# Four chained cross-attention layers on one core: the first slot's scores and exponentials made by query

## Chip, core and metric

One core of a Trainium2 chip runs the whole program. The metric is the device time in microseconds; three runs of the kernel before gave a median of 640.25 us (639.57 to 642.29). One more execution was profiled.

## What is computed

Four cross-attention layers follow one another on x (4 batches, 256 queries, 160 channels, 20 heads of 8) over one context (4 batches, 256 keys, 256 channels). Every layer adds a residual. The first layer, cut to what matters:

```
q = heads(x @ W_q); k_t = heads(text @ W_k); v_t = heads(text @ W_v)       # text: keys 0..251
probs_t = softmax(q k_t^T * 8**-0.5)
text_out = probs_t @ v_t
qsem = l2norm(probs_t @ text)                       # 256 channels a head
sem = qsem @ l2norm(ip).T                           # ip: keys 252..255
probs_ip = softmax(q k_ip^T * 8**-0.5 + 0.5 * sem) * spatial_mask
x = (text_out + probs_ip @ v_ip) @ W_out + b_out + x
```

The other layers are alike, with two or four separate softmaxes over parts of the keys; the product of probabilities and text, 256 columns wide for each head, exists in the first layer alone.

## The kernel before

A **slot** is one batch of one layer: slots 0 to 3 are layer 0, 16 slots in all. A slot has 20 steps, one for each head. Each engine runs its own hand-written order of the steps, and semaphores tie them together; negative slots (-3, -2, -1) are the filling, in which slots 0 to 2 are prepared.

For each slot the queries and keys are projected (`Q` and `K`, L827 and L848, into bank 5 or 6), split into three bf16 parts (high and middle on ScalarE, L1028; the remainder on VectorE, L1412; the low part on GpSimd, L1585), stored to HBM by SyncE's queue and read back as stacks `qstack` and `kstack` of 48 rows, in which one bf16 matmul gives a score in nearly full precision. These scores are made twice. First by query (L725, `score_for_max`): a **unit** is two heads by 128 queries, `bank` 128x512; VectorE takes the negated row maxima (L1275) and copies the image scores (L1279). A **quad** is four heads, four units. The maxima are split too (L1467 to L1475, `split_maxima`), turned by TensorE (`M`, L908), copied by ScalarE, stored and read back as six more rows of `qstack`. Then by key (L741, `score_for_exp`, 54 rows): the maximum is subtracted within the matmul, and ScalarE's Exp (L1048) writes `probs`, keys on the partitions, one 128x512 bank for each head. From four steps later the text product reads them (L819, eight matmul instructions for each head, 128x269 fp32), ScalarE squares it for the norm (L1081) and VectorE copies its last 13 columns (L1313). Three banks serve this product, so it waits for the copies.

What sets the order: `score_units(s, h)` says which units a step has, from a table FIRST_QUADS for slots -2 to 0 (there the kernel works ahead: by the end of slot 0 it has the units of 13 quads), and PLACES says at which step of a slot each helper operation ("hop") stands: K, Q, V (value projection, L883), VIP, VW, NORM, M. A slot's K and Q are made three slots ahead. In a step TensorE issues the pair's scores by key (even steps), the step's units, the text product, then its hops. ScalarE's input loads are issued by its own queue in program order, as are SyncE's stores and reads, each of which waits for its semaphore with everything behind it.

Of the kernel before, what the change touches and what calls it, by code (L numbers as in the profile page):

```python
# [104 lines left out]
FIRST_QUADS = {-2: [[], [], [0], [1], [2]], -1: [[3], [], [], [], []], 0: [[4, 5], [6, 7], [8, 9], [10], [11, 12]]}  # L105


def score_units(s, h):


    j, u = divmod(h, 4)
    quads = FIRST_QUADS[s][j] if s in FIRST_QUADS else [s * QUADS + j + 8] if s > 0 else []
    if h % 2 < len(quads):
        a, k = divmod(quads[h % 2], QUADS)
        return [(a, k, u - u % 2 + i) for i in range(2)] if a < SLOTS else []
    return []


def max_groups(a):

    return [(0, 2), (2, QUADS)] if a == 0 else [(0, QUADS)]
# [11 lines left out]
def group_index(a, g):  # L133

    return a + g + (len(max_groups(0)) - 1 if a else 0)
# [20 lines left out]
def values_step(s):  # L156
# [24 lines left out]
SPLIT_FIRST = {-2: [(15, 0, 0)], -1: [], 0: [(3, 0, 1), (11, 1, 0)]}  # L181
# [10 lines left out]
def regime(s):  # L192


    if s < 0:
        return "filling" if s < -1 else "before"
    if s <= B:
        if s == 0:
            return "first"
# [16 lines left out]
def hops(s):  # L216
# [5 lines left out]
    if ahead is not None:  # L222
        keys["K"] = [("K", ahead)]
        keys["Q"] = [("Q", ahead)]
# [10 lines left out]
    if s == -1:  # L235
        keys["NORM"] = [("NORM", 0)]
        keys["VIP"] = [("VIP", 0)]
    if s == 0:
        keys["VW"] = [("VW", 0), ("VW", 1)]
        keys["VIP"] = [("VIP", 1)]  # L240
# [5 lines left out]
    if s == -2:  # L246
        keys["M"] = [("M", 0, 0)]
        keys["V"] = [("V", 0, 0)]
    if s == 0:
        keys["M"] = [("M", 0, 1), ("M", 1, 0)]  # L250
# [17 lines left out]
FIRST, LAST = -3, SLOTS  # L268
# [19 lines left out]
def score_banks(s):  # L288

    return [2, 3, 4] if s < 0 else [2, 3] if s < B else [2, 3, 7]  # L290
# [15 lines left out]
class Plan:  # L306


    def __init__(self):
# [14 lines left out]
        self.unit, self.group_units, last, n = {}, {}, {}, 0  # L324
        for s in range(FIRST, LAST + 1):
            for h in range(H):
                for unit in score_units(s, h):
                    banks = score_banks(s)
                    bank = banks[n % len(banks)]
                    self.unit[unit] = (n, bank, last.get(bank))  # L330
                    last[bank] = n
                    n += 1
        for a in range(SLOTS):
# [31 lines left out]
def program(nc, t):  # L365
    plan = Plan()
    with ExitStack() as ctx:
# [41 lines left out]
        vals_mid = sb("vals_mid", [P, 2, KT, H, 32])  # L409
        vals = [vals_wide[:, :, :, :, 0:32], vals_mid[:], vals_wide[:]]  # L410
# [28 lines left out]
        steered = sb("steered", [P, 2, KT * S])  # L439
# [1264 lines left out]
```

## Time and profile before

| | |
|---|---|
| median of three runs | 640.25 us |
| profiled execution | 643.69 us, span 641.9 us |
| TensorE (PE) busy | 557.0 us, 87% |
| VectorE (DVE) / ScalarE (ACT) / GpSimd (POOL) busy | 390.3 / 385.7 / 153.4 us |
| mean granted clock of TensorE | 0.91 |
| first score by key, first text product, first score by key of slot 1 | 52.3, 64.5, 111.1 us |

The page's slices show where the span is not alike (one digit for 16 us, tenths; PEclk is the granted share of TensorE's 2.4 GHz):

```profile
PE   8277999989999999997787978888899899888884
PEclk9555899999999999997776789899988999999997
DMA  4967410440171031003114041423533425310100
```

Read them from the left. The second to fourth slice (16 to 64 us) are the filling: TensorE is partly idle and its clock is at half. From the fifth to the eighteenth slice, the four slots of layer 0, it is full and at full clock. After 290 us come the layers without the text product.

### The profile page before, as it was taken

The page shows a single profiled execution, that of the slowest core. Times are in us where ns is not written, and L with a number is a line of the kernel's source. Part 1 is how long each engine was busy: PE and PEld are TensorE (multiplying, and loading weights), DVE is VectorE, ACT ScalarE, POOL GpSimd, SP SyncE. Part 2 cuts the span into 40 slices and gives each one's busy share as a digit, 9 for nine tenths or more (in the row PEclk, how much of TensorE's full clock was granted, in tenths as well). Part 3 has the DMA queues.
Part 4 walks back from the last instruction along what each step waited for, and adds up shares of the span by engine and source line. Part 5 has one row for each costly group of instructions (what it writes and reads, how often), then busy time and mean ns, then how long its engine had stood idle before and what let it go on. Part 6 is the DMA issues. An engine that isn't in the chain of part 4 may idle for free.

```text
span 641.9 us, 12259 instructions
## 1 busy us (share of the span) xinstructions
PE 557.0 (87%) x4084; PEld 363.5 (57%) x4084; DVE 390.3 (61%) x1588; ACT 385.7 (60%) x963; POOL 153.4 (24%) x259
## 2 busy tenths in 40 slices
PE   8277999989999999997787978888899899888884
PEld 4134776767777777774454545455565565554442
DVE  1365556544455455428765899987867878768121
ACT  2123556676577567655845677786756665656661
POOL 6101100200110010004334475751411211112021
PEclk9555899999999999997776789899988999999997
DMA  4967410440171031003114041423533425310100
GB/s 136 239 113 178 114 56 23 122 98 8 32 200 51 3 86 42 9 16 85 29 39 92 10 119 34 105 65 77 131 71 71 110 71 106 77 29 0 28 11 10
DMA packets 61201, 46.45 MB, mean 72 GB/s; under 512 B 4281, under 2 KB 59641, under 8 KB 61141
## 3 DMA queue, kind: packets, MB, share of 16 engines
q1 hardware_dynamic: 58469, 43.62, 28.7%
q10 hardware_dynamic: 2672, 2.05, 1.3%
q8 instruction: 34, 0.56, 0.4%
q14 instruction: 26, 0.21, 0.1%
HBM read 28.05 MB, written 17.61 MB: 71 GB/s over the span
## 4 chain that ended last, share of the span: by engine, by line
PE 62%; DVE 19%; ACT 9%; issue 4%; DMA 3%; POOL 2%; SPq 0%; DVEq 0%; POOLq 0%; ACTq 0%
PE bank L819 21%; PE bank L827 8%; DVE negmax L1275 8%; PE bank L741 6%; PE bank L848 5%; PE bank L789 5%; PE bank L883 4%; PE bank L725 4%; ACT probs L1048 4%; PE bank L796 3%; DVE bank L1302 2%; DVE bank L1290 2%; DMA qstack<-q_dram 2%; DVE rest L1412 2%; PE bank L919 1%
## 5 line engine op out<-in xcount | busy, mean ns | idle before, releaser
L1275 DVE TENSOR_REDUCE negmax<-bank 128x2 f32<-128x154 f32 (+5 forms) x640 | 202.2, 369 | 19.2 <-PE bank L725 18.3
L1048 ACT ACTIVATE probs<-bank 128x512 f32<-128x512 f32 x280 | 153.8, 596 | 50.8 <-PE bank L741 34.5
L819 PE MATMUL bank<-early_late,probs 128*128 128x269 f32 x640 | 164.4, 402 | 3.8 <-DVE parts_out L1313 3.6
L819 PEld LDWEIGHTS bank<-early_late,probs 128*128 128x128 f32 x640 | 117.8, 191 | 36.2 <-issue 9.5
L1081 ACT ACTIVATE bank<-bank 128x256 f32<-128x256 f32 x160 | 59.4, 371 | 65.0 <-PE bank L819 63.8
L741 PE MATMUL bank<-qstack,kstack 54*128 54x256 bf16 (+1 forms) x640 | 66.1, 285 | 32.8 <-ACT probs L1048 13.0
L725 PE MATMUL bank<-kstack,qstack 48*128 48x256 bf16 x640 | 68.3, 291 | 16.0 <-DMA qstack<-q_dram 10.0
L1313 DVE COPY parts_out<-bank 128x13 f32<-128x13 f32 x160 | 26.0, 169 | 70.6 <-ACT bank L1081 70.0
L741 PEld LDWEIGHTS bank<-qstack,kstack 54*128 54x128 bf16 (+1 forms) x640 | 20.0, 95 | 85.5 <-ACT probs L1048 44.6
L1598 POOL TENSOR_TENSOR steered<-steered,semk 128x512 f32<-128x512 f32 x40 | 51.2, 1281 | 57.9 <-ACT steered L1028 57.9
L1576 POOL TENSOR_TENSOR early_late<-vals_wide,colscale 128x26 f32<-128x26 f32 x80 | 17.1, 236 | 174.2 <-PE bank L819 173.2
L1290 DVE CUSTOM_DVE_ANT_0 bank<-bank,semq 128x179 f32<-128x179 f32 x160 | 51.4, 362 | 0.0
L796 PE MATMUL bank<-probs,vals_mid 128*32 128x256 f32 x640 | 49.0, 429 | 0.0
L725 PEld LDWEIGHTS bank<-kstack,qstack 48*128 48x128 bf16 x640 | 33.4, 100 | 24.4 <-issue 14.0
L848 PE MATMUL bank<-ctxT,wk 128*80 128x77 f32 (+4 forms) x320 | 45.4, 289 | 1.8 <-DVE rest L1412 1.2
L1028 ACT ACTIVATE early_late<-bank 128x256 f32<-128x256 f32 (+1 forms) x60 | 27.4, 457 | 30.6 <-PE bank L789 17.8
L848 PEld LDWEIGHTS bank<-ctxT,wk 128*80 128x80 f32 x320 | 35.9, 166 | 11.9 <-issue 6.6
L827 PE MATMUL bank<-attnT,wo 80*80 80x256 f32 x128 | 36.5, 417 | 1.7 <-ACT wT L1028 0.7
L1302 DVE TENSOR_TENSOR bank<-bank,semk 128x512 f32<-128x512 f32 x40 | 27.8, 695 | 16.7 <-PE bank L741 16.5
L1585 POOL TENSOR_TENSOR ksplit<-rest,ksplit 80x512 bf16<-80x512 f32 x16 | 18.5, 1157 | 80.8 <-ACT ksplit L1028 80.8
L1417 DVE SCALAR_TENSOR_TENSOR xT<-bank,bo,xT 80x256 f32<-80x256 f32 x32 | 13.9, 475 | 38.5 <-PE bank L827 27.3
L827 PE MATMUL bank<-xT,wq 80*80 80x256 f32 x128 | 34.0, 405 | 2.5 <-DVE xT L1417 1.2
(117 smaller groups left out, 708.9 us busy)
## 6 DMA issues: line engine op xcount, KB each, us to landing
kstack<-k_dram SPq DMA_DIRECT2D x32, 240.0 KB
qstack<-q_dram SPq DMA_DIRECT2D x32, 240.0 KB, 4.7
k_dram<-ksplit SPq DMA_DIRECT2D x16, 240.0 KB, 3.7
q_dram<-qsplit SPq DMA_DIRECT2D x16, 240.0 KB, 2.3
k_dram<-ksplit SPq DMA_DIRECT2D x16, 160.0 KB, 2.9
q_dram<-qsplit SPq DMA_DIRECT2D x16, 160.0 KB, 2.0
early_late<-in_text SPq DMA_DIRECT2D x4, 512.0 KB
early_late<-in_text SPq DMA_DIRECT2D x4, 496.0 KB
```

The lines of the kernel that those rows point to most:

```text
L725: return mm(out[:, i * T:(i + 1) * T], qstack[r0:r0 + ROWS, batch(a), 2 * j + i, qt * P:(qt + 1) * P], kstack[r0:r0 + ROWS, batch(a), 2 * ...
L741: return mm(bank[plan.st[s * H + h][0]][:, c * S:(c + 1) * S], kstack[r0:r0 + rows, batch(s), h // 2, c * P:(c + 1) * P], qstack[r0:r0 + r ...
L796: ins = mm(bank[4][i * rows:(i + 1) * rows, 0:S], buf[:, s % 2, part, h, :], probs[:, (s * H + h) % 8, part, :], start=(part == 0), stop=( ...
L819: ins = mm(out[:, 0:E + COLS], probs[:, n % 8, c, qt * P:(qt + 1) * P], text[:, batch(s) % 2, n % RING, c, 0:E + COLS], start=(c == 0), st ...
L827: ins = mm(out[0:HALF, half * cols:(half + 1) * cols], w[:, k, half * HALF:(half + 1) * HALF], src[:, k, :], start=(k == 0), stop=(k == 1 ...
L848: ins = mm(out[0:HALF, part * T + a:part * T + z], wk[l][:, g, e, part * HALF:(part + 1) * HALF], ctxT[:, e, b * T + a:b * T + z], start=( ...
L1048: nc.scalar.activation(probs[:, n % 8].rearrange("p c q -> p (c q)"), source, ACT.Exp, scale=SCALE).then_inc(probs_ready, 1)
L1081: nc.scalar.activation(y, y, ACT.Square, accum_out=norm2[:, s % 2, qt, h:h + 1]).then_inc(y_squared, 1)
L1275: return nc.vector.tensor_reduce(dst[:, :, g:z], src[:, :, lo:hi].rearrange("p s (g k) -> p s g k", g=z - g), AX.X, ALU.max, negate=True)
L1290: ins = nc.vector.tensor_tensor_reduce(out=x, in0=x, in1=semq[:, a % 2, qt * T + lo:(qt + 1) * T], scale=-1.0, scalar=3.0e38, op0=ALU.add, ...
L1302: tt(scores, scores, semk[:, s % 3], ALU.add).then_inc(st_steered[0], 1)
L1598: tt(scores, scores, semk[:, s % 3], ALU.add).then_inc(st_steered[1], 1)
```

## The change

- **Filling.** It has one slot (FIRST = -1) instead of three. Only K and Q of slot 0, NORM and V of slot 0 are made in it; K and Q of slots 1, 2 and 3 move into slot 0 (steps 1, 6, 15 and 3, 9, 18), VIP of batches 0 and 1 and VW too. The order by hand of slots 0 and 1 is new (`first_units`).
- **Quads 0 and 1 of slot 0 from the projections.** `mask_keys` (VectorE) writes the keys of a quad from the projection's bank four times, each with the other heads zeroed (`kmask`, 80 x 1024 for a quad); ScalarE copies the queries whole (`qfull`). `score_direct` then makes a unit with one fp32 matmul of 80 rows, 128 x 512 out, with no split, store or stack. Quads 2 to 4 go by the stacks as before.
- **Exponentials of slot 0 by query.** `row_maxima`: VectorE's maximum over 252 keys, the copy of the image scores, and the scaled maximum. `exponentials_by_row`: for each unit ScalarE makes two Exp of 128x252 with the row maximum as bias into `rows`. `rows_turned`: TensorE transposes them, eight fp32 128x128 for each pair of heads, into the banks where the scores by key stood, and ScalarE copies them to `probs`. Slot 0's second scores (L741) and its two M groups are gone; slot 1's maxima now go in two groups.
- **Queues.** ScalarE issues all its input loads at the start, 18 of them; VectorE's copies of the image keys are replaced by a load. Sqrt and Exp of NORM come first on ScalarE. SyncE loads the text first and works through slots 0 to 3 in a straight order. The zeroing of `vals_mid` moves to step 12 of slot 0 on GpSimd.

The core of the diff:

```diff
+    for j in range(DIRECT):
+        table[-1][4 + 4 * j] = own[j][:2]
+        table[-1][5 + 4 * j] = own[j][2:]
+    for j in range(DIRECT, QUADS):
+        for step, units in enumerate((own[j][:1], own[j][1:2], own[j][2:])):
+            table[0][4 * j - 4 + step] = units
+    for h, count in ((8, 1), (9, 1), (11, 2), (12, 1), (13, 1), (15, 2), (16, 2), (17, 2), (18, 2), (19, 2)):
+        table[0][h] = table[0][h] + [second.pop(0) for _ in range(count)]
+    for h in range(2):
+        table[1][h] = [second.pop(0) for _ in range(2)]
+    for h in range(2, 12):
+        table[1][h] = [third.pop(0) for _ in range(2)]
+    for h in (12, 13, 14, 16, 17, 18):
+        table[1][h] = [fourth.pop(0) for _ in range(2)]
...
-    "filling": dict(K=[1], Q=[3], V=[13], M=[16]),
-    "before": dict(K=[1], Q=[5], NORM=[7], VIP=[7]),
-    "first": dict(K=[2], VW=[6, 10], VIP=[8], V=[11], M=[4, 13], Q=[18]),
+    "filling": dict(K=[1], Q=[3], NORM=[0], V=[7]),
+    "first": dict(K=[1, 6, 15], Q=[3, 9, 18], VIP=[8, 11], VW=[10, 14], V=[12], M=[17]),
...
-FIRST, LAST = -3, SLOTS
+FIRST, LAST = -1, SLOTS
...
+            def score_direct(j, u):
+                qt, half = heads_of(u)
+                return mm(bank[plan.unit[(0, j, u)][1]][:], qfull[:, half, qt * P:(qt + 1) * P], kmask[:, j, half],
+                          start=True, stop=True)
...
+            def rows_turned(h):
+                if h == 0:
+                    pe.wait_ge(loaded_const, 16 * CONSTANTS)
+                pe.wait_ge(rows_ready, row_units(h // 4, 3))
+                for i in range(2):
+                    last = plan.st[h + i][1]
+                    if last is not None:
+                        scores_left(pe, last)
+                    out = bank[plan.st[h + i][0]]
+                    for c in range(KT):
+                        for qt in range(QT):
+                            ins = nc.tensor.transpose(out[:, c * S + qt * P:c * S + (qt + 1) * P],
+                                                      rows[:, h // 4 % 2, qt, h % 4 + i, c * P:(c + 1) * P], ident[:])
+                    ins.then_inc(st_full, 1)
...
             pe.wait_ge(warm_zeroed, 1)
-            for _ in range(3):
-                mm(bank[0][:], probs[:, 0, 0, 0:P], probs[:, 0].rearrange("p c q -> p (c q)"), start=True, stop=True)
+            warm(2)
...
+                    if (s, h) == (FIRST, 0):
+                        warm(1)
...
+                dst = probs[:, n % 8].rearrange("p c q -> p (c q)")
+                if s == 0:
+                    copy(dst, source).then_inc(probs_ready, 1)
+                    return
...
+            def exponentials_by_row(j, u):
+                qt, half = heads_of(u)
+                source = bank[plan.unit[(0, j, u)][1]]
+                act.wait_ge(rowmax_ready, row_units(j, u))
+                if j >= 2:
+                    act.wait_ge(st_full, st_count(0, 4 * (j - 2) + 3))
+                text_keys = SEGS[0][0][1]
+                for i in range(2):
+                    h = half + 2 * i
+                    ins = nc.scalar.activation(rows[:, j % 2, qt, h, 0:text_keys], source[:, i * T:i * T + text_keys],
+                                               ACT.Exp, bias=row_bias(qt, 4 * j + h), scale=SCALE)
+                ins.then_inc(rows_ready, 1)
...
+                    if key == ("K", 0):
+                        act.wait_ge(keys_masked, 1)
+                    if key == ("Q", 0):
+                        copy(qfull[:].rearrange("p h q -> p (h q)"), src[0:HALF]).then_inc(direct_ready, 1)
...
+                mark(nc.vector.tensor_reduce(raw, src[:, :, 0:SEGS[0][0][1]], AX.X, ALU.max, negate=True), "row")
+                nc.vector.tensor_copy(s_ip[:, 0, qt].rearrange("p (s e) n -> p s e n", e=2)[:, 2 * j:2 * j + 2, half, :],
+                                      src[:, :, T - NIP0:T]).then_inc(s_free, 1)
+                marked("row")
+                ts(negmax[:, 0, qt, 2 * H + h0:2 * H + h0 + 3:2], raw, SCALE, None, ALU.mult).then_inc(rowmax_ready, 1)
...
+            def mask_keys(j, src):
+                k = src[0:HALF].rearrange("p (e t) -> p e t", e=2).unsqueeze(2).broadcast_to([HALF, 2, 2, T])
+                heads = headmask[:, 2 * j:2 * j + 2].unsqueeze(1).unsqueeze(3).broadcast_to([HALF, 2, 2, T])
+                return tt(kmask[:, j].rearrange("p e (s t) -> p e s t", s=2), k, heads, ALU.mult)
```

Counted out, the new table has 8 units in the filling, 28 in slot 0 (12 own, 16 of slot 1) and 36 in slot 1; before, the first six quads (24 units) stood ahead of the first text product, 28 units behind it in slot 0, and 20 in slot 1.

## Rows read from the trace of the kernel before

**Rows 1.** Windows, all engines: us, then busy (instructions) of each, PEclk, DMA share, GB/s.

```profile
17.10:64.50 47.40, 27.83 (x126) 16.39 (x126) 25.30 (x98) 12.20 (x22) 5.44 (x8) 0.50 0.82 176
64.50:111.10 46.60, 46.08 (x254) 33.57 (x252) 27.60 (x122) 25.99 (x88) 4.25 (x15) 0.96 0.25 64
111.10:165.30 54.20, 52.35 (x295) 39.48 (x294) 27.41 (x125) 36.01 (x117) 6.89 (x24) 1.00 0.28 69
```

**Rows 2.** Chain that ended last, first 64 us: start, us, what.

```profile
14.85 1.16 POOL qsplit L1585
...
18.39 7.62 DMA qstack<-q_dram
```

**Rows 3.** Timeline of TensorE, first 17 us: start, us, what, count.

```profile
1.45 5.49 PE L983 MATMUL bank<-probs 128*128 128x512 f32 x6 [1.45 <-DVE probs L1477]
7.56 2.43 PE L848 MATMUL bank<-ctxT,wk 128*80 128x252 f32 x16 [0.62 <-DMA ctxT<-in_ctxT]
9.85 1.93 PE L827 MATMUL bank<-xT,wq 80*80 80x256 f32 x8
```

**Rows 4.** Timeline of TensorE, the rest of the filling and the first text product.

```profile
29.81 2.71 PE L883 MATMUL bank<-wv_keys,ctxT 128*128 128x176 f32 x8
...
38.57 4.59 PE L848 MATMUL bank<-ctxT,wk 128*80 128x252 f32 x16
...
43.63 3.70 PE L827 MATMUL bank<-xT,wq 80*80 80x256 f32 x8
...
64.50 3.95 PE L819 MATMUL bank<-early_late,probs 128*128 128x269 f32 x8
```

**Rows 5.** Timeline of ScalarE and its queue (ACTq): load issues, a table load.

```profile
1.19 0.69 ACTq L560 DMA_DIRECT2D xT<-in_xT  x1
...
14.14 0.36 ACTq L1197 DMA_DIRECT2D segmask<-in_segmask  x1
...
17.48 0.45 ACTq L1199 DMA_DIRECT2D wvip<-in_wvip  x1
...
49.37 1.28 ACT L1098 ACT_TABLE_LOAD   x1
```

**Rows 6.** Timeline of VectorE: a remainder, and the maxima of one unit.

```profile
10.73 0.69 DVE L1412 TENSOR_TENSOR rest<-bank,ksplit 80x512 f32<-80x512 f32 x1 [9.33 <-ACT ksplit L1028]
...
26.85 0.74 DVE L1275 TENSOR_REDUCE negmax<-bank 128x2 f32<-128x504 f32 x2
```

**Rows 7.** DMA issues: count, KB each, median us to landing.

```profile
qstack<-q_dram SPq DMA_DIRECT2D x32, 240.0 KB, 4.7
```

**Rows 8.** Timeline of TensorE within slot 0, at full clock.

```profile
79.27 1.25 PE L935 MATMUL bank<-ip_keys,wvip 128*80 128x160 f32 x8
...
105.39 0.39 PE L741 MATMUL bank<-qstack,kstack 54*128 54x256 bf16 x4
105.62 0.38 PE L725 MATMUL bank<-kstack,qstack 48*128 48x256 bf16 x4
```

**Rows 9.** One line, L919, fp32 transposes: ns min/median/max, first and last start.

```profile
L919 PEld LDWEIGHTS bank<-ident,early_late x160: 137/141/231, 324.2 to 630.8; 128*128 128x128 f32 x160
L919 PE MATMUL bank<-ident,early_late x160: 270/273/472, 324.4 to 631.0; 128*128 128x128 f32 x160
```

**Rows 10.** Timeline of TensorE, 311 and 483 us: before a rise of the clock.

```profile
311.16 2.50 PE L883 MATMUL bank<-wv,ctxT 128*128 128x160 f32 x8
...
483.70 1.11 PE L919 MATMUL bank<-ident,early_late 128*128 128x128 f32 x4
```

**Rows 11.** Windows of TensorE alone: us, busy (instructions), PEclk, DMA share, GB/s.

```profile
310.65:314.07 3.42, 3.42 (x22) 0.50 0.02 5
314.07:317.50 3.43, 2.09 (x28) 1.00 0.00 0
...
481.30:484.74 3.44, 3.44 (x28) 0.50 0.29 79
484.80:488.00 3.20, 2.45 (x35) 1.00 0.37 102
```

More of the change, by code:

```diff
@@ L102, in t_rounds, with quad_units, first_units @@
     return [list(range(i, min(i + n, units))) for i in range(0, units, n)]
[L105 removed]
+DIRECT = 2
+def quad_units(a, j, order=(0, 1, 2, 3)):
+    return [(a, j, u) for u in order]
+def first_units():
+    own = [quad_units(0, j) for j in range(QUADS)]
+    second = [unit for j in range(QUADS) for unit in quad_units(1, j, (1, 0, 3, 2))]
+    third = [unit for j in range(QUADS) for unit in quad_units(2, j)]
+    fourth = [unit for j in range(3) for unit in quad_units(3, j)]
+    table = {-1: {h: [] for h in range(H)}, 0: {h: [] for h in range(H)}, 1: {h: [] for h in range(H)}}
+    for j in range(DIRECT):
[12 more added lines that the diff above has]
+        table[1][h] = [fourth.pop(0) for _ in range(2)]
+    return table
+FIRST_UNITS = first_units()
+LATER_QUADS = {}
 def score_units(s, h):
+    if s in FIRST_UNITS:
+        return FIRST_UNITS[s][h]
     j, u = divmod(h, 4)
[L112 removed]
+    quads = LATER_QUADS[s][j] if s in LATER_QUADS else [s * QUADS + j + 8] if s > 0 else []
     if h % 2 < len(quads):
@@ L195, in regime @@
     if s < 0:
-        return "filling" if s < -1 else "before"
+        return "filling"
     if s <= B:
-        if s == 0:
-            return "first"
+        if s < 2:
+            return ("first", "second")[s]
         return "text" if s < B else "after text"
@@ L221, in hops @@
     keys = {}
-    if ahead is not None:
-        keys["K"] = [("K", ahead)]
-        keys["Q"] = [("Q", ahead)]
+    made = [0] if s < 0 else [1, 2, 3] if s == 0 else [ahead] if ahead is not None else []
+    keys["K"] = [("K", x) for x in made]
+    keys["Q"] = [("Q", x) for x in made]
     if next2 is not None and layer(next2) == 1:
@@ L265 @@
 }
-FIRST, LAST = -3, SLOTS
+IMAGE["second"] = IMAGE["text"]
+FIRST, LAST = -1, SLOTS
 def hops_at(step):
@@ L758, in score_pair @@
                                 ins.then_inc(st_full, 1)
+                for unit in units:
+                    if unit[0] == 0 and unit[1] < DIRECT:
+                        score_direct(*unit[1:]).then_inc(s_full, 1)
+                units = [unit for unit in units if unit[0] or unit[1] >= DIRECT]
                 for k in range(2):
@@ L979, in hop, with warm @@
                 ins.then_inc(hop_full, 1)
+            def warm(count):
+                for _ in range(count):
+                    mm(bank[0][:], probs[:, 0, 0, 0:P], probs[:, 0].rearrange("p c q -> p (c q)"), start=True, stop=True)
             pe.wait_ge(warm_zeroed, 1)
-            for _ in range(3):
-                mm(bank[0][:], probs[:, 0, 0, 0:P], probs[:, 0].rearrange("p c q -> p (c q)"), start=True, stop=True)
+            warm(2)
             for s in range(FIRST, LAST + 1):
```

237 lines of the change are left out of this document (147 added, 90 removed).

## Prediction, made before the changed kernel had run

> **What bounds the kernel now.** I read the slices of the page first, then the windows by stage, then the chain of the first 64 us, then TensorE's timeline. Three stretches matter. Up to 64.5 us, where the first text product starts [rows 4], TensorE is busy 27.8 of the last 47.4 us and its clock is at half [rows 1]: the filling is bound by a chain, not by an engine. That chain runs through projection, split, store and stack. The last low part of slot 0 is made at 14.85, its stack lands at 26.0 (18.39 + 7.62) [rows 2], and behind it lie maxima, their turn and reload, and two more slots' projections at half clock (K 4.6 us, Q 3.7 us; the same rows at full clock are 2.4 and 1.9) [rows 3, 4]. From 64.5 to 111.1 (the rest of slot 0) TensorE is busy 46.1 of 46.6 us, in slot 1 52.4 of 54.2 [rows 1]: there every microsecond of TensorE work is a microsecond of time. VectorE (27.6 and 27.4) and ScalarE (26.0 and 36.0) have room. So the question is one subtraction: how much earlier the first text product starts, less the TensorE work that is now behind it.
>
> **When the text products start afterwards.**
> ScalarE first issues 18 loads. Eight small ones took from 14.14 to 17.93, 0.47 each, a wide one 0.69 [rows 5]. Eleven small and seven wide from 0.74 on: 0.74 + 5.2 + 4.6 = 10.5 us. Then two table loads at 1.28 [rows 5] with Sqrt between: 13.3; VectorE has finished NORM by 12.6. The projections themselves are ready earlier (the 1.45 warm-up, K from 7.56, Q from 9.85 [rows 3]), so the text load of 1 MB beside them has 3 us of cover; without the cover it costs what it delays them. `mask_keys` is 80x1024, and 80x512 took 0.69 [rows 6]: twice its streaming, 1.2, done at 13.9. Then on ScalarE the high part (0.6), on VectorE the remainder (0.7), on ScalarE the middle part and `qfull` (0.6 each): the first direct score can start at **16.5**.
> A direct unit is one fp32 matmul of 512 columns, two instructions. Six such instructions took 5.49 us at the start, 0.86 apart [rows 3]: 1.71 a unit at half clock, 0.87 at full. VectorE needs about 1.0 a unit (0.74 for the maxima now [rows 6]; copy and scaling, which waits for the maximum, some 0.3), ScalarE about 0.7 (estimate, from the 0.6 of a 512-column activation and a second start), and there are four banks, so at half clock TensorE sets the pace. Quad 0: 6.8 us, to 23.3. V, 2.7 at half clock [rows 4]: to 26.0.
> **The clock** decides the rest. It stayed at half through K and Q, 128*80 and 80*80, 8.7 us without a gap [rows 4], and I expect the same of 80-row direct scores. It rose at 314.07 after a full-array V of 2.5 us in a stretch without gaps [rows 10, 11]. V now stands between two quads without a gap, so I take a rise at about 27.4. Then quad 1: 1.4 us at half and 2.8 at full, to 30.2. Slot 0's steps 0 to 4: three turned pairs, K and Q of slot 1, one unit. The text has no transposes; those of later layers load their weights in 0.14 at full clock and stream beside it, 0.27 each with the tail [rows 9]: 0.14 each if the loads set the pace, as I take it, 1.1 a pair. They do overlap: four took 1.11 at half clock, tail included [rows 10], so a pair is under 2.2 even there. So 3.3 + 2.3 + 1.8 + 0.2 = 7.6, the first text product at **37.8**. Slot 0's own stack is wanted only there: its last part is ready at 19.7, and with 1.7 for the store, 1.2 for issues and 4.7 to 7.6 for the landing [rows 2, 7] it is in by 30.
>
> **What is gained ahead:** 64.5 - 37.8 = 26.7. The first eight text instructions took 3.95 at half clock [rows 4] against 1.9 at full; if the clock is up by then, 1.9 more.
>
> **What TensorE has more behind the first text product.**
> Eight pairs turned instead of scored: 1.1 against 0.23 (105.39 to 105.62 [rows 8]), 8 x 0.87 = 7.0.
> K of slots 2 and 3, 2.3 each at full clock (7.56 to 9.85 [rows 3]): 4.6; Q of slot 2: 1.8; Q of slot 3 was there already.
> VIP of slot 0: 1.2 [rows 8]. One M group less in slot 0, one more in slot 1: nothing.
> Units: 28 and 28 in slot 0; 36 instead of 20 in slot 1, eight pairs at 0.31 [rows 8]: 2.5; single units cost a little more each: 0.4.
> Sum 17.5, all of it exposed.
>
> **Waits that are new.** At step 8 of slot 0 TensorE wants the stack of slot 1. Its Q ends at 36.4, but ScalarE takes the middle part only at step 5, behind the squares of head 1 (about 43), the low part is ready at 44.3, store 2.2, issue 1.2, landing 4.7 [rows 7]: 52. TensorE arrives at 50.5: 1.5 us, between nothing and 4. Behind this waiting matmul stand that step's text product and VIP, and through them ScalarE. M of slot 1 stands at step 17 and is wanted 7.5 us later; copy, store and reload need some 6 (estimate: two DMAs and their issues, at most the 4.7 for one [rows 7]): nothing, up to 2. The row exponentials lie behind ScalarE's squares: 12 units x 0.7 = 8.4 us in slot 0. From step 4 to 15 ScalarE then has some 34 us of work in TensorE's 44, and each quad has a spare step of 2 us or more between its last unit and its turn. I put 1.5 us (0 to 5) for these hand-offs. VectorE in slot 1 gets 12 us more in 54, hidden. GpSimd's zeroing at step 12 holds the placing of values 2 us of a slack of two steps: nothing, else 2. The three image loads, the Sqrt moved to the start: counted above.
>
> **Sum.** -26.7 - 1.9 + 17.5 + 1.5 + 1.5 = **-8.1 us**. The profiled execution of 643.69 (span 641.9, 1.8 around it) would be 635.6. It lay 3.4 above the median; the difference carries over: **632.1** from 640.25.
>
> **One rule against the rows.** Four fp32 transposes, 1.1 us, stood in the last part of 481.3 to 484.7, a stretch at half clock after which it was full [rows 10, 11]. So transposes at least did not stop a rise. The Trainium skill (TensorE: Matmul & The Clock Gate, Part 4: PE-mode transpose) says that transposes do not count as TensorE activity. By that rule the clock would fall back between 30 and 38 us; that is the third rival.
>
> **Rivals.**
> 1. *The clock stays at half until the text product* (the slower side). V stood dense in the filling before too, with gaps around it, and nothing rose (17.1 to 64.5 is 0.50 throughout [rows 1, 4]). Then quad 1 is 6.8, three turned pairs at 0.23 a transpose [rows 9] 5.5, K 4.5, Q 3.6, unit 0.3: the text starts at 46.7, 8.9 later; the saving of 1.9 in it is gone, and a second such stretch may cost 1.5 more. 632.1 + 12.3 = **644.4**. It decides if no rise has come by the end of quad 1; it turns the sum at 8.1. For it: three quarters of the early work is 80 wide or high. Against: V is 128*128 and now has no gaps. Chance 0.15.
> 2. *Queues and hand-offs.* The stack of slot 1 lands like that of slot 0 before (7.6 instead of 4.7: 2.9) and ScalarE's squares wait for row exponentials (2 more): **637**. For: SyncE's queue takes K1, Q1, text, K2 in strict order. Against: its earlier transfers are fewer. Chance 0.18.
> 3. *The clock falls back over the transposes.* Turned pair 0.6 more, Q 1.8 more, another pair 0.6, the text's first stretch 1.9: about 5, **637**. Against it stand the rows at 484 us. Chance 0.08.
> 4. *The clock is still full at 16.5.* It was at half from 17.1 on, soon after the first slots' projections [rows 1, 3]. Then quad 0 is paced by VectorE at 1.0 a unit, V 1.4, quad 1 4: text at 33.6, **628**. Chance 0.06.
> 5. *It doesn't do what it says*: the first products still wait for stack or constants, as the loads are all in flight together (the DMA engines were already 0.82 busy in the filling [rows 1]): **640**. Chance 0.05.
> The forecast itself has 0.48.
>
> **Range and chances.** From 627 (case 4, less small waits) to 643.5, where most of rival 1 is left out. What this kernel's measurement can tell from no change is about 0.5%, 3.2 us: faster means under 637.0, slower over 643.5. Faster: nearly all of the forecast (0.44), half of rivals 2 and 3, case 4, together 0.64. Slower: two thirds of rival 1 and a little of the rest, 0.12. Same 0.24.
>
> **What would show it.** PE's timeline: direct scores from 16.5 at 0.86 an instruction; the clock's rise between 25 and 29; the first L819 row at 37.8, at 0.24 an instruction. Slot 1's first score by key at 100.5 (37.8 + 46.6 - 1.9 + 15.0 + 3.0). A wait for `qstack<-q_dram` at step 8. Slots 2 and 3 as before. Wrong if ScalarE's issues take longer than 10.5, if V leaves the clock at half, or if L1313 or row exponentials appear as releasers of TensorE in slots 0 and 1 for more than 5 us.

## The result, and the profile after

| | before | predicted | after |
|---|---|---|---|
| median, us | 640.6 (4 runs) | 632.1 (627.0 to 643.5) | 650.66 (4 runs) |
| ratio to before | | 0.987 | 1.0135 [1.0095, 1.0174] |
| profiled execution (span) | 643.69 (641.9) | 635.6 | 649.95 (647.9) |
| first text product | 64.50 | 37.8 | 40.05 |
| first score by key of slot 1 | 111.1 | 100.5 | 109.58 |
| of slot 2 | 165.3 | 157.2 | 169.05 |
| of slot 4 (layer 1 begins) | 288.9 | 280.8 | 292.69 |
| of slot 5 | 332.9 | 324.8 | 341.51 |

The kernel is slower, by 1.35%, and the predicted time and range are both wrong; none of the five rivals gives this time either. One of the four executions after took 1304.27 us, twice the others; the ratio leaves it out, and the other three lie between 647.72 and 651.38 with a median of 649.95. The filling gave what it should (24.5 us earlier); 23 of them were spent before slot 1 began, where 16 were allowed, and 7.6 more behind it. Profile to profile the change is +6.3 us where the sum said -8.1. Between the medians (640.6 and 649.95) it is 9.4; the rest is that the profiled run of before lay 3.1 above its median.

Page of after, slices (one digit for 16.2 us, tenths):

```profile
PE   5898789999999999995777878888899899888884
PEclk8599899999999999997777899899998999999997
DMA  8846213440072032001304132514524424210100
```

The half clock of the filling is gone but for the second slice. The fifth slice shows an 8 in both pages, for different reasons: before, the half clock of the filling lasted to 68.3 us; now the clock falls inside slot 0, at 70.6.

Windows of after: slot 0 from its first text product, and slot 1 (us, then busy and instructions of each engine, granted clock, DMA share, GB/s). They answer to the last two of [rows 1].

```profile
40.05:109.58 69.53, 59.75 (x330) 44.02 (x330) 31.20 (x125) 37.39 (x116) 9.82 (x19) 0.98 0.36 91
109.58:169.05 59.47, 56.91 (x327) 40.11 (x328) 40.18 (x181) 36.69 (x118) 7.18 (x24) 1.00 0.32 74
```

TensorE's busy time in slot 0 grew by 13.7 us (59.75 against 46.08), near the 13.1 of the sum (15.0 less the 1.9 saved by the clock); some 2 of it is work at half clock. But TensorE was idle 9.8 us, where before it was idle 0.5 and where I had allowed 3. **The miss in slot 0 is idle time, not added work.** What ended it, by the waits of TensorE between 40 and 112 us (total, times, longest):

```profile
PE bank L799 <- ACT shared L1175: 5.1, 4, 2.0
PE bank L925 <- ACT maxT L1138: 1.2, 1, 1.2
PE bank L799 <- DMA qstack<-q_dram: 0.8, 1, 0.8
```

L799 is the score by query (L725 before), L1175 the row exponential, a wait that the kernel before cannot have. Of the other lines of the kernel after, L793 is the direct score, L816 a turned pair, L917 the text product, L946 K, L925 Q, L981 V, L1032 VIP, L1042 VW and L1138 ScalarE's copies and splits; in the edited kernels below they are up to ten lines further on. The longest of TensorE's waits for row exponentials, on TensorE and then on ScalarE:

```profile
64.14 2.08 PE L917 MATMUL bank<-early_late,probs 128*128 128x269 f32 x8
66.65 1.28 PE L1042 MATMUL bank<-wo,vbT 80*80 80x160 f32 x8 [0.43 <-DVE rest L1572]
69.94 0.40 PE L799 MATMUL bank<-kstack,qstack 48*128 48x256 bf16 x4 [2.00 <-ACT shared L1175]
70.26 3.66 PE L917 MATMUL bank<-early_late,probs 128*128 128x269 f32 x8
```

```profile
66.54 0.19 ACT L1209 ACTIVATION_READ_ACCUMULATOR bank<-bank 128x1 f32 x1
67.97 0.43 ACT L1138 ACTIVATE vw<-bank 80x320 f32<-80x320 f32 x1 [1.24 <-PE bank L1042]
68.31 1.53 ACT L1175 ACTIVATE shared<-bank,negmax 128x252 f32<-128x252 f32 x4
```

Read it as a ring. Two units of slot 0 stand in their banks. ScalarE alone frees these, with its row exponentials, and in its written order those come last in a step: behind the squares (L1209), which wait for the text product, and behind the copy of VW, which waits for TensorE's VW. The maxima were there from 65.9 (VectorE's last scaling, 65.74 and 0.17 long), and the exponentials began at 68.31, after 1.24 us in which ScalarE was idle. They end at 69.8, and only then can TensorE write the next units. The eight text matmuls behind that wait took 3.66 where they had taken 2.08: the clock was at half from 70.6 to 74.0.

The start, ScalarE's queue and TensorE:

```profile
3.97 0.45 ACTq L1129 DMA_DIRECT2D identb<-in_identb  x1
4.45 1.46 ACTq L1129 DMA_DIRECT2D spatial<-in_spatial  x1
5.94 1.20 ACTq L1129 DMA_DIRECT2D bo<-in_bo  x1
...
12.92 1.28 ACT L1226 ACT_TABLE_LOAD   x1 [12.92 <-issue]
```

```profile
18.66 7.20 PE L793 MATMUL bank<-vals_mid,qfull 80*128 80x512 f32 x8 [7.81 <-ACT qfull L1138]
25.65 2.55 PE L981 MATMUL bank<-wv_keys,ctxT 128*128 128x176 f32 x8
28.00 4.42 PE L793 MATMUL bank<-vals_mid,qfull 80*128 80x512 f32 x8
32.25 1.04 PE L816 MATMUL bank<-ident,shared 128*128 128x128 f32 x8
...
40.05 2.08 PE L917 MATMUL bank<-early_late,probs 128*128 128x269 f32 x8
```

The sequence is that of the forecast, 2.2 us late throughout: the issues ended at 12.92, not 10.5. A direct quad took 7.0 at half clock (6.8 forecast), V stood between them, the clock rose at 29.64, some 1.4 after V's end as forecast, and a turned pair took 1.04 (1.1).

The beginning of layer 1, slot 4, where before all was quiet:

```profile
292.91 0.40 PE L799 MATMUL bank<-kstack,qstack 48*128 48x256 bf16 x4
296.10 1.48 PE L1053 MATMUL bank<-ctxT 128*77 128x179 f32 x4 [2.79 <-DVE rest L1572]
297.37 1.83 PE L1058 MATMUL bank<-kfull,qfull 80*128 80x77 f32 x8
298.99 3.66 PE L946 MATMUL bank<-ctxT,wk 128*80 128x77 f32 x16
```

The same place in the kernel before:

```profile
289.16 0.40 PE L725 MATMUL bank<-kstack,qstack 48*128 48x256 bf16 x4
289.49 0.83 PE L956 MATMUL bank<-ctxT 128*77 128x179 f32 x4
290.15 1.01 PE L961 MATMUL bank<-kfull,qfull 80*128 80x77 f32 x8
292.35 2.01 PE L848 MATMUL bank<-ctxT,wk 128*80 128x77 f32 x16 [1.18 <-DVE rest L1412]
```

The product over the full context waits 2.79 us for a remainder of VectorE, and what follows runs at half clock. Its code was not touched. From slot 4 on the two helper banks are dealt in turn over the whole list of hops; the new schedule has one hop fewer ahead of slot 4, so every later hop changes banks, and this product now comes into bank 5 right behind Q, whose bank is not read out yet. Before it had bank 6 to itself.

### The profile page after: what moved, and what is told of

Same layout as the page of the kernel before. It is cut to its first block, busy times and chain, and to the rows that moved or that the text cites. A ratio compares the mean times of both kernels' runs of the same rounds, so it can differ in the third digit from the quotient of the medians.

```text
span 647.9 us, 12389 instructions
## 1 busy us (share of the span) xinstructions
PE 560.3 (86%) x4122; PEld 368.8 (57%) x4122; DVE 392.2 (61%) x1583; ACT 398.8 (62%) x1003; POOL 153.7 (24%) x260
## 4 chain that ended last, share of the span: by engine, by line
PE 58%; DVE 21%; ACT 11%; issue 5%; POOL 2%; ACTq 2%; DMA 1%; SPq 0%; DVEq 0%; POOLq 0%
PE bank L917 19%; DVE negmax L1431 8%; PE bank L925 8%; PE bank L831 5%; PE bank L886 4%; PE bank L946 4%; PE bank L981 4%; ACT probs L1162 4%; PE bank L799 3%; DVE bank L1458 2%; PE bank L893 2%; DVE bank L1446 2%; PE bank L793 2%; DVE rest L1572 2%; PE bank L1015 1%
## 5 line engine op out<-in xcount | busy, mean ns | idle before, releaser
L1431 DVE TENSOR_REDUCE negmax<-bank 128x2 f32<-128x154 f32 (+3 forms) x600 | 187.4, 365 | 18.9 <-PE bank L799 18.1
L1162 ACT ACTIVATE probs<-bank 128x512 f32<-128x512 f32 x260 | 142.9, 595 | 44.9 <-PE bank L831 26.6
L917 PE MATMUL bank<-early_late,probs 128*128 128x269 f32 x640 | 166.3, 403 | 3.0 <-DVE parts_out L1469 2.8
L917 PEld LDWEIGHTS bank<-early_late,probs 128*128 128x128 f32 x640 | 116.7, 191 | 36.2 <-issue 10.3
L1209 ACT ACTIVATE bank<-bank 128x256 f32<-128x256 f32 x160 | 59.3, 371 | 75.2 <-PE bank L917 74.3
L831 PE MATMUL bank<-qstack,kstack 54*128 54x256 bf16 (+1 forms) x600 | 60.1, 277 | 33.2 <-ACT probs L1162 13.8
L799 PE MATMUL bank<-kstack,qstack 48*128 48x256 bf16 x624 | 62.7, 275 | 6.3 <-ACT shared L1175 5.1
L1760 POOL TENSOR_TENSOR shared<-shared 128x512 f32<-128x512 f32 x40 | 51.4, 1286 | 56.7 <-ACT shared L1138 56.7
L1446 DVE CUSTOM_DVE_ANT_0 bank<-bank,shared 128x179 f32<-128x179 f32 x160 | 51.4, 362 | 0.0
L1138 ACT ACTIVATE early_late<-bank 128x256 f32<-128x256 f32 (+1 forms) x60 | 27.3, 455 | 28.3 <-PE bank L886 17.8
L946 PE MATMUL bank<-ctxT,wk 128*80 128x77 f32 (+4 forms) x320 | 42.6, 280 | 0.6 <-ACT vw L1138 0.6
L799 PEld LDWEIGHTS bank<-kstack,qstack 48*128 48x128 bf16 x624 | 31.2, 96 | 14.5 <-issue 10.0
L946 PEld LDWEIGHTS bank<-ctxT,wk 128*80 128x80 f32 x320 | 34.9, 161 | 7.4 <-issue 4.0
L1458 DVE TENSOR_TENSOR bank<-bank,shared 128x512 f32<-128x512 f32 x40 | 27.8, 695 | 15.2 <-PE bank L831 15.2
L925 PE MATMUL bank<-attnT,wo 80*80 80x256 f32 x128 | 35.2, 405 | 1.1 <-ACT attnT L1138 0.7
L925 PE MATMUL bank<-xT,wq 80*80 80x256 f32 x128 | 32.0, 385 | 4.7 <-DVE xT L1581 1.2
L886 PE MATMUL bank<-probs,vals_wide 128*64 128x256 f32 (+1 forms) x320 | 33.1, 391 | 0.8 <-ACT early_late L1138 0.8
```

Of the source, the lines that this page charges most:

```text
L799: return mm(out[:, i * T:(i + 1) * T], qstack[r0:r0 + ROWS, batch(a), 2 * j + i, qt * P:(qt + 1) * P], kstack[r0:r0 + ROWS, batch(a), 2 * ...
L831: return mm(bank[plan.st[s * H + h][0]][:, c * S:(c + 1) * S], kstack[r0:r0 + rows, batch(s), h // 2, c * P:(c + 1) * P], qstack[r0:r0 + r ...
L886: ins = mm(bank[4][r:r + wide, shifted * S:(shifted + 1) * S], columns[:, k:k + wide], probs[:, (s * H + h) % 8, part, :], start=(part == ...
L917: ins = mm(out[:, 0:E + COLS], probs[:, n % 8, c, qt * P:(qt + 1) * P], text[:, batch(s) % 2, n % RING, c, 0:E + COLS], start=(c == 0), st ...
L925: ins = mm(out[0:HALF, half * cols:(half + 1) * cols], w[:, k, half * HALF:(half + 1) * HALF], src[:, k, :], start=(k == 0), stop=(k == 1 ...
L946: ins = mm(out[0:HALF, part * T + a:part * T + z], wk[l][:, g, e, part * HALF:(part + 1) * HALF], ctxT[:, e, b * T + a:b * T + z], start=( ...
```

## The experiments

The theory after this reading: (a) ScalarE's issues cost 2.2 at the start, (b) the ring of row exponentials and the clock's fall some 6 in slot 0, (c) the swapped helper banks 2 to 3 from slot 4 on, (d) units in odd steps 2.8 in slot 1. The rival: the transposes, 8 a pair, are simply too much work for a full TensorE, and the waits are where the surplus shows. "First text" and "slot 1" are the places in the profile as in the table above; "slot 4" is its length, 43.95 in the kernel before, 48.8 in that after.

**Bank order** (c).

```diff
-    return [5] if 0 <= s < B else [5, 6]
+    return [5] if 0 <= s < B else [5, 6] if s < 0 else [6, 5]
```

> The changed kernel with one edit: from slot 4 on the helper operations alternate between banks 6 and 5 in the other order, as they fell before the change, which had one helper operation more ahead of them. Theory A (the new kernel's helper banks fell the other way round, so FULL at the start of slot 4 stands behind the query projection of slot 6 in bank 5): the wait of 2.8 us before FULL and the half clock after it go, slot 4 is 44 us instead of 48.8, and the time falls by 3 to 5 us. Rival (slot 4 differs by the phase of the clock alone): no change, within 1 us.

Measured: 649.19 us, ratio 1.0126 [1.0045, 1.0206]; slot 4 45.56 us, span 644.7. TensorE's timeline at the same place:

```profile
293.94 0.83 PE L1053 MATMUL bank<-ctxT 128*77 128x179 f32 x4
294.61 1.01 PE L1058 MATMUL bank<-kfull,qfull 80*128 80x77 f32 x8
296.80 3.50 PE L946 MATMUL bank<-ctxT,wk 128*80 128x77 f32 x16 [1.18 <-DVE rest L1572]
```

The wait of 2.79 is gone and the 1.18 of before is back: the bank is its cause. Whether the time falls these runs don't say; they lie between 646.1 and 654.0.

**The same edit in the kernel before**, where it makes the order wrong.

> The kernel before with the same edit, which here turns the banks from slot 4 on the wrong way round. Theory A: slower by 2 to 5 us, with a wait of about 2.8 us for the remainder (L1412) before FULL in slot 4. Rival (phase of the clock): no change, within 1 us.

Measured: 648.39 us against 640.34, ratio 1.0123 [1.0052, 1.0194]; slot 4 47.17 us instead of 43.95. So the order of two banks alone slows the kernel before. The medians say more (8 us) than the profile (its span is 641.5 where that of before was 641.9, but that run lay 5 below the median of its five, and the profiled run of before 3 above its own); the difference is not explained.

**Row exponentials first** (b): in slot 0 ScalarE makes them at the head of a step, ahead of squares and hop copies.

```diff
+                    if s == 0:
+                        rows_of_step(s, h)
                     done = behind(s, h)
```

> The changed kernel, in slot 0 ScalarE makes a step's row exponentials before it squares that step's text product, not after. Theory B (a score bank with a unit of slot 0 stays taken until ScalarE has made its exponentials, and these stand behind squares that end after TensorE's own step): TensorE's waits on L1175 (5.9 us) go, and the clock no longer falls at 70.6; from the first text product to slot 1 it takes 62 to 65 us instead of 69.5; time 4 to 7 us lower. Rival C (ScalarE only trades one lateness for another, its squares now hold the three text banks): waits on parts_out take the place, within 2 us of no change.

Measured: 644.05 us, ratio 1.0052 [1.001, 1.0094]; first text 39.12, slot 1 103.80. Slot 0 is 4.9 us shorter (64.67), and L1175 is gone from TensorE's waits:

```profile
PE bank L799 <- DMA qstack<-q_dram: 1.9, 1, 1.9
PE bank L925 <- ACT maxT L1138: 1.2, 1, 1.2
PE bank L946 <- ACT vw L1138: 0.7, 1, 0.7
```

The stack of slot 1 is now what TensorE meets next at step 8, with 1.9 us (1.5 forecast), and the clock fell behind that wait, from 54.7 to 58.1.

**Six loads moved to SyncE** (a): context and x of batches 1 to 3, behind the text load.

```diff
             load_text(0)
+            for b in range(1, B):
+                load_ctx(sp, b)
+                load_x(sp, b)
```

> The changed kernel with the loads of context and x of batches 1 to 3 issued by SyncE, which is idle from 4 to 16 us, not by ScalarE. Theory D (the first direct score waits for ScalarE to be done with 18 issues): it starts at about 14.8 instead of 18.7, and the time falls by 3.5 to 4. Rival (loads in flight or masks bind anyway, or TensorE later waits for the stacks instead): under 1.5.

Measured: 647.79 us, ratio 1.0089 [1.0049, 1.0129]. ScalarE's queue is free at 8.42 instead of 12.92:

```profile
8.42 1.28 ACT L1226 ACT_TABLE_LOAD   x1 [8.42 <-issue]
```

The direct scores start at 14.16, the first text at 34.61: 4.5 us of issues are 5.4 us of the first text. Slot 1 starts at 103.29, 6.3 earlier, and the four waits for row exponentials are still 5.1. So nothing covers ScalarE's issues, and (a) and (b) are separate. By the medians the edit is worth 2 to 3 us of the whole, and the two intervals overlap. One thing more: behind the same wait of 2.00 us the clock stayed full here.

```profile
65.32 0.39 PE L802 MATMUL bank<-kstack,qstack 48*128 48x256 bf16 x4 [2.00 <-ACT shared L1175]
65.64 2.08 PE L920 MATMUL bank<-early_late,probs 128*128 128x269 f32 x8
```

So the fall at 70.6 in the kernel after followed the wait, but does not follow it each time; it was worth some 1.6 us there, and the wait itself is the larger part.

**Pairs not turned** (the rival): four bf16 products of the stacks in place of the eight transposes.

```diff
-                            ins = nc.tensor.transpose(out[:, c * S + qt * P:c * S + (qt + 1) * P],
-                                                      rows[:, h // 4 % 2, qt, h % 4 + i, c * P:(c + 1) * P], ident[:])
+                        ins = mm(out[:, c * S:(c + 1) * S], kstack[r0:r0 + ROWS, 0, h // 2, c * P:(c + 1) * P],
+                                 qstack[r0:r0 + ROWS, 0, h // 2, :], start=True, stop=True)
```

> The changed kernel with the turning left out: in place of the eight transposes of a pair of heads TensorE makes the four bf16 score products as before the change, of which nothing is subtracted; the row exponentials are still made but nobody reads them. So slot 0 attends wrongly, and every other instruction is the same. Theory (the turned heads are exposed TensorE work, 0.8 us a pair): seven to eight pairs behind the first text product, so slot 1 begins 6 to 8 us earlier, and the time falls by as much. Rival (TensorE waited for ScalarE in those steps anyway, and the waits take over what the transposes leave): 2 us or less.

Measured: 650.49 us, ratio 1.016 [1.0112, 1.0209]: no gain. Slot 0 takes 70.75 us with 58.4 of work:

```profile
39.04:109.79 70.75, 58.38 (x301) 40.91 (x301) 31.23 (x125) 38.00 (x118) 9.84 (x19) 0.93 0.36 89
```

```profile
PE bank L799 <- ACT shared L1177: 6.7, 5, 2.0
PE bank L799 <- DMA qstack<-q_dram: 1.8, 1, 1.8
```

Both waits grew and the granted mean fell to 0.93 from 0.98. As long as ScalarE's order sets the pace, nothing is gained by taking the transposes away. The rival falls for the kernel as it is.

**Lighter maxima in slot 1** (a rival to (d): VectorE sets slot 1): those of slot 3's first three quads over 8 keys.

> The changed kernel, but VectorE looks for the maxima of slot 3's first three quads, which now fall into slot 1, in 8 keys instead of 252, so slot 3's exponentials are not scaled as they should be: twelve units at 0.1 instead of 0.6 us. Theory E (slot 1 is 2.8 us longer than its added matmuls because VectorE is late with two units in every step): slot 1 lasts 56.6 to 58 us instead of 59.5. Rival F (what slot 1 lost is in its first twelve steps or in the wait for the tables of ScalarE): 59 or more.

Measured: 654.0 us, ratio 1.0188 [1.0138, 1.0238]. VectorE's busy time in slot 1 fell from 40.2 to 34.4, the slot from 59.47 to 58.92. So VectorE is not what makes slot 1 long; it is TensorE (56.9 of 59.5 us busy in the window above). In ten other profiles with this schedule slot 1 takes 59.44 to 59.47, whatever was changed ahead of it. The whole is no faster: in this profile the stretch from slot 4 on, where nothing was changed, took 358.9 us, the longest of all; this is not explained.

**V behind both direct quads**, at step 11 of the filling.

```diff
-    "filling": dict(K=[1], Q=[3], NORM=[0], V=[7]),
+    "filling": dict(K=[1], Q=[3], NORM=[0], V=[11]),
```

> The changed kernel with the value projection of slot 0 behind both quads of the filling (step 11) and not between them. If it was this full-width product that raised the clock at 29.6 us, both quads now run at half clock, 1.71 us a unit, and the rise comes with or after the value projection, some 3 us of time more ahead of the first text product. Rival (direct scores alone raise the clock after some time): quad 1 is as fast as before.

Measured in one execution: 652.92 us.

```profile
18.10 14.02 PE L793 MATMUL bank<-vals_mid,qfull 80*128 80x512 f32 x16 [7.65 <-ACT qfull L1138]
31.91 2.55 PE L981 MATMUL bank<-wv_keys,ctxT 128*128 128x176 f32 x8
34.26 1.72 PE L816 MATMUL bank<-ident,shared 128*128 128x128 f32 x8
35.81 2.37 PE L946 MATMUL bank<-ctxT,wk 128*80 128x252 f32 x16
```

14 us of direct scores without a gap ran at half clock to their end; the clock rose at 35.64, again after V, as the forecast had read from [rows 10, 11]. In the ten other profiles with V right behind the first quad the rise also came with or after V: from 1.4 us after V's start (26.00 and 27.4, with the row exponentials first) to 4.4 us (25.82 and 30.2, bank order). V's place between the quads is worth 2.7 us of the first text (42.73), though the direct scores began 0.6 earlier.

**The three edits together**: bank order, row exponentials first, six loads by SyncE.

> The changed kernel with the edits of e1, e3 and e4 together. If the three are separate: 5.8 (row exponentials first), 5 to 6 (loads by SyncE) and 3 (banks) less than 650.7, so 636 to 637, and 0.5% below the kernel before. If one takes over from another: 641 or more.

Measured: 635.24 us against 641.29, ratio **0.9901 [0.9874, 0.9928]**: this kernel beats both. First text 35.92, slot 1 99.06, slot 4 45.40, span 634.6. Slot 0 in it:

```profile
35.92:99.06 63.14, 57.49 (x330) 42.84 (x330) 31.39 (x125) 37.16 (x116) 9.81 (x19) 1.00 0.42 101
```

6.4 us shorter than in the kernel after; the clock stayed full from 25.6 to 285.0. Of the 6.4, 4.1 are idle time, and 2.3 are busy time, for the same work without the stretch at half clock. Those 2.3 are not owed to the edits alone: with two of the edits (below), where slot 0 has the same code, the clock fell at 50.9 behind a wait of 2.2 us for the stack, and slot 0 took 65.0.

**Row exponentials first, and not turned.**

> e3 (row exponentials ahead of the squares) and e5 (slot 0's heads not turned, four bf16 products in place of eight transposes, so slot 0 attends wrongly) together. e5 alone gave nothing; if that is because the waits for row exponentials filled what the transposes left, then without those waits the transposes are exposed: slot 1 begins 5 to 8 us earlier than in e3 (103.8). Rival (something else paces slot 0, the stack or VectorE): within 2 us of e3.

Measured: 644.42 us, ratio 1.0066 [1.0041, 1.009]: as without the second edit. Slot 0's work is 56.3 us instead of 59.2, the slot 63.4 instead of 64.7. The wait for slot 1's stack took 3.5 us instead of 1.9, and the clock fell twice, at 55.2 behind that wait and at 96.1.

**All of ScalarE's late loads by SyncE, and NORM behind the first direct quad.** This is the kernel of the three edits with these two changes on top.

> e8 with all constants and value weights issued by SyncE as well, and NORM with its two table loads behind quad 0 (step 6 of the filling) instead of at the start. ScalarE is then free at 4.5 us and the first direct score waits for the projections alone: about 12 instead of 14.4, the first text product at 33 or a little earlier, and 1 to 3 us below e8 (635.2), so 632 to 634. Rival (the two table loads now delay quad 0's or quad 1's row exponentials by as much, or the stack of slot 1, which e8 waited 2 us for, takes it all): within 1 us of e8.

Measured: 638.95 us, ratio 0.9974 [0.9952, 0.9996], against 0.9901 for the three edits.

```profile
10.52 1.28 ACT L1138 ACT_TABLE_LOAD   x1 [10.52 <-DVE vals_mid L1417]
11.82 0.59 ACT L1138 ACTIVATE ksplit<-bank 80x512 bf16<-80x512 f32 x1
```

```profile
22.03 2.69 PE L989 MATMUL bank<-wv_keys,ctxT 128*128 128x176 f32 x8
24.52 7.03 PE L801 MATMUL bank<-vals_mid,qfull 80*128 80x512 f32 x8
```

The issues are gone from ScalarE, but a table load now stands behind the mask and ahead of the first split, inside the chain: the direct scores start at 14.33, as before the edit (14.42). NORM's small product in front put V 0.6 us later, the clock did not rise until 34.0 this time, and the second quad took 7.0 instead of 4.5. So V does not bring a rise at once in every trace. The first text (40.46) came 4.5 us later; whether the shift of V, the small product or neither made the clock rise late, this one trace doesn't show.

**Two edits**, the three without the bank order.

> e8 without the turned-round banks, so with FULL behind slot 6's query projection as the change has it. Theory A: 3 us (2 to 5) above e8 in the same call, slot 4 some 3 us longer or its clock lower. Rival (the banks matter only in the phase of the clock that e1 happened to have): no difference beyond 1 us.

Measured: 639.31 us, ratio 1.0006 [0.998, 1.0031]; first text 34.77, slot 1 99.78. Against 0.9901 [0.9874, 0.9928] with the bank order the intervals do not touch (two chips, each with its own runs of before). The two profiles show little of it: 352.7 and 352.4 us from slot 4 to the end. The profiles of all kernels, sorted by bank order, from slot 4 to the end: mean 352.2 us (351.3 to 352.9) in the five with bank 6 for the product, mean 355.1 (352.7 to 358.9) in the nine with bank 5. Slot 4 alone takes 44.0 to 45.6 with bank 6 and 45.9 to 48.8 with bank 5.

**The three edits, and not turned.**

> The kernel of e8 (row exponentials first, loads of batches 1 to 3 on SyncE, bank order 6, 5), and in it the eight fp32 transposes of each pair of slot 0 replaced by four bf16 products of the stacks, 0.23 us for about 1.1. Left out: slot 0's probabilities are not its row exponentials, so the output is wrong there. In the trace of e8 TensorE spends 8.96 us on the turned pairs and never waits long there. If what hid the transposes in e5 and e9 was other waits and the falls of the clock, which e8 no longer has, they are now exposed: slot 1 starts 5 to 7 us before e8's 99.06, at 92 to 94, and the time is about 629. If TensorE is held by something else at every pair (the stack of slot 1 at step 8 above all, which it would then reach earlier), slot 1 starts less than 2 us earlier, at 97 to 99, the time is 633 to 635, and the waits grow by what the transposes gave up.

Measured: 641.95 us, ratio 1.0023 [0.9994, 1.0052]: neither of the two expectations. TensorE's timeline:

```profile
34.86 0.61 PE L821 MATMUL bank<-qstack,kstack 48*128 48x256 bf16 x4 [7.63 <-DMA qstack<-q_dram]
35.40 4.59 PE L951 MATMUL bank<-ctxT,wk 128*80 128x252 f32 x16
...
46.05 3.95 PE L922 MATMUL bank<-early_late,probs 128*128 128x269 f32 x8
```

The edit brings a wait of its own: the first pair now needs slot 0's stack, which is in at 34.8, TensorE is idle for 7.6 us, and the clock is at half until 50.9. So in this kernel turning row exponentials buys 10 us of the first text, as the first pairs need no stack. In the two kernels not turned whose six loads are left with ScalarE it buys none (39.04 against 40.05, and 39.47 against 39.12): there the direct scores ended at 32, when the stack was in. Of the transposes' price only the stretch behind the first text can be read:

```profile
46.05:107.57 61.52, 55.18 (x301) 39.25 (x300) 31.30 (x125) 37.54 (x117) 9.84 (x19) 0.96 0.40 100
```

61.5 us against 63.1, with its first text product at half clock (3.95 where 2.08 would do). The seven pairs take 1.8 us instead of 6.9, with the waits behind them left out (the 8.96 of the expectation has 2.0 of such waits in it). Taking that 1.9 of the clock off, some 3.5 of these 5.2 us are time here; an estimate from these rows, as the stack's wait also grew, from 2.0 to 2.6.

## Why the prediction was wrong, step by step

The times from one matmul's start to the next one's, summed by line, with TensorE's waits between them left out, are called start-to-start below.

- **What bounds the filling: right.** The chain was what held it. 24.5 us of the predicted 26.7 came.
- **ScalarE's issues, 10.5: failed, 12.92.** The step took 0.47 for each small load from the eight of [rows 5]. Sixteen took 0.42 to 0.75; two, `spatial` and `bo`, took 1.46 and 1.20, where in the kernel before they took 0.50 and 0.45 at 15.5 and 16.0. In the kernel after they stand behind SyncE's text load (issued 2.89 to 3.78). With six loads put on SyncE behind the same text load, SyncE's next issue, a context load that took 0.71 before it, took 4.52. So the slow issues stand soon after a large load, in both traces; that this load makes them slow is not shown, for `identb`, at 3.97 behind it too, took 0.45. The Trainium skill (Perfetto Trace Analysis, DMA Instruction — HWDGE (DVE, Sync)) says that an issue's record covers the wait for a descriptor generator that two queues share, besides the generation. No SyncE issue lay beside the two long ones here, so in this case the time is not one of the two queues waiting for the other's issue. The cost: 2.25 us of the first text, and by the experiment on the six loads nothing covers it. The prediction had named issues longer than 10.5 as a sign of being wrong.
- **The clock's rise: right, with some luck.** Forecast between 25 and 29 at a start of 16.5, 29.64 at a start of 18.66. The experiment on V shows that 14 us of direct scores alone brought no rise and that one came behind V; but with V 0.6 us later and a small product ahead of it the rise came only at 34.0. And in the kernel before the same V, between gaps, was followed by a rise (33.0, in the profile of the bank order) or by none. The text product was at full clock from its first row. Rival 1 falls here. Rival 3, the clock falling over the transposes, falls too: between 29.64 and 40.04, with 24 of them in 10.4 us, it was full, and in the experiment on V it rose in the middle of a turned pair. The Trainium skill (TensorE: Matmul & The Clock Gate, Part 4: PE-mode transpose) says that such transposes do not count as busy time in the way of other products. The fall that the prediction derived from this did not come; but these rows do not refute the sentence, as 6.7 of the 9.8 us of work there was other products. The clock did fall later in slot 0, each time behind waits of TensorE, and also without transposes (55.2 and 96.1 with the row exponentials first and not turned). Rival 4 falls, as the clock was at half from 12.6 on, and so does rival 5: no direct score or turned pair of the filling waited for a stack or a constant.
- **TensorE's added work, 15.0 in slot 0: near, and somewhat too high.** The busy time grew by 13.7 for 13.1 (15.0 less the 1.9 of the faster clock), but that nearness is luck: 2.3 of it is half clock, and the same slot at full clock throughout (57.49 in the kernel of the three edits) is 11.4 above before. The pairs were set too high: there are seven behind the first text product, not eight (56 transposes), at 1.0 each start-to-start, so 7.1 - 1.6 = 5.5 for the 7.0.
- **"All of it exposed": failed in this kernel.** Taking the transposes away gained nothing while ScalarE's order set the pace. In the kernel with the three edits, an estimated 3.5 of 5.2 are exposed.
- **Hand-offs, 1.5 (0 to 5): the step that failed most.** The text looked at the turned pairs ("each quad has a spare step") and at ScalarE's busy share. It did not ask who frees a unit's bank. Before, VectorE's maximum did; now a row exponential does, and that engine's order has put it behind work that itself waits for TensorE. Measured: 5.1 us of waits at L799 and then the clock's fall at 70.6; slot 0 took 69.5 us for 62.7, the 6.8 of the sum below. Putting the exponentials first takes 4.9 us from the slot. The prediction's own sign of being wrong, row exponentials as releasers of TensorE for more than 5 us, is there. The rest of the idle time, 4.5 us in shorter waits for copies and remainders and for slot 1's stack, was under-sized too: in the kernel of the three edits 5.6 us are still idle, where 3.5 had been allowed in all. Rival 2 named "ScalarE's squares wait for row exponentials", the wrong way round: exponentials waited, behind squares and copies.
- **The stack of slot 1, 1.5: about right.** 0.8, and 1.9 once slot 0 was faster.
- **Units in slot 1, 2.5: mis-sized, 5.3.** The units cost 2.6 more start-to-start, as forecast. But the start-to-start time of the text products also rose, from 38.5 to 40.0 with the same 161 instructions. Units now stand in nearly every step and break up the pairs of text products, which I take to be the reason; no run isolates it. Of the remaining 1.1, 0.7 is idle time (2.6 against 1.9). The experiment with lighter maxima shows that hardly any of it is VectorE's.
- **Slots 2 and 3 as before: right**, 57.4 and 66.2 us in both. **"As before" from slot 4 on, implied by the sum: failed.** 2.3 us between the two profiles. The turn of two banks, a thing the diff does not show, is behind it: with the old order the stretch is back at 351.3 us, for 353.0 before and 355.2 after. It is a term that I had no row for; a list of who has which bank in each hop would have shown it.

The terms that missed: 2.25 (issues) + 6.8 (slot 0) + 2.8 (slot 1) + 2.3 (slot 4 on) = 14.2, of the 14.4 between -8.1 and +6.3. What stays open: the 8 us that the bank order costs the kernel before by its medians, against 1 to 3 in profiles; why a few of the issues are slow and not those beside them; and why a wait of 2.0 us is followed by a fall of the clock in one execution and not in another.

## What to carry to other kernels

When a change gives a buffer a new reader, look at where that reader's instruction stands in its engine's order, and at whether anything ahead of it waits for the engine that wants the buffer back: a ring costs idle time though every engine has room. When a schedule gains or loses one item, see what is dealt out by its number (banks, buffers, queues), far behind the change too. Work put on a full engine is not all exposed, and taking it away again is only a test once the waits beside it are gone.

## What the runs showed that I had not expected

- Two small loads cost ScalarE 1.46 and 1.20 us to issue soon after a 1 MB load, 0.50 and 0.45 elsewhere; on SyncE right behind that load, 4.52 for what took 0.71 before it.
- 14 us of gapless 80-row fp32 products left the clock at 1.2 GHz. In eleven profiles the rise to 2.4 GHz came 1.4 to 4.4 us after the start of a full-array V of some 2.5 us. It is not certain to: in the kernel with V from 22.03 instead of 21.40 (and a small product ahead of it) the rise came at 34.04 instead of 25.62.
- The same code and the same wait do not always meet the same clock: behind 2.00 us of idle time TensorE's clock fell in the kernel after and stayed full in the one with six loads by SyncE.
- A table load that nobody wrote stands right ahead of the first activation that needs it and behind what that one waits for (10.52, behind the mask): taken out of the idle start it cost its 1.28 us in the chain.
